# First-projection weights issued by SyncE, and weight conversions in half as many pieces, in an eight-core state-space block

**Profiler page.** One profiled execution on the slowest core, in us unless ns is written; L12 is line 12 of the kernel. 1 busy time (PEld: TensorE's weight loads), 2 busy tenths in 40 slices (PEclk: granted clock), 3 DMA queues, 4 the chain that ended last, 5 costly groups with the idle time before them and its releaser, 6 DMA issues.

```text
span 3427.8 us, 59026 instructions; the slowest of 8 cores (3379.8 to 3427.8 us)
## 1 busy us (share of the span) xinstructions
PE 2297.9 (67%) x22112; PEld 1609.9 (47%) x22112; DVE 2152.5 (63%) x1830; ACT 1764.9 (51%) x2972; POOL 595.4 (17%) x836
## 2 busy tenths in 40 slices
PE   5132344336744486998777997877996948859667
PEld 4121122224532364575455574465663635737566
DVE  2055346536665684898977899867999349880010
ACT  2153346425544563868754967836866428551222
POOL 2011111011211121222111221111220201202222
PEclk9566677668877698999798998998997979969888
DMA  8557444655744367454366463665462553515655
GB/s 140 79 110 159 83 89 108 90 114 129 182 102 103 109 177 185 156 164 146 117 137 190 146 174 105 156 162 173 152 174 64 154 158 126 154 49 168 201 185 179
DMA packets 322570, 475.36 MB, mean 139 GB/s; under 512 B 102810, under 2 KB 232314, under 8 KB 322162
## 3 DMA queue, kind: packets, MB, share of 16 engines
q0 software_dynamic: 207584, 365.02, 40.0%
q1 hardware_dynamic: 114708, 106.57, 12.4%
HBM read 468.15 MB, written 71.34 MB: 157 GB/s over the span
## 4 chain that ended last, share of the span: by engine, by line
PE 40%; issue 27%; DMA 14%; ACT 10%; DVE 6%; POOL 2%; SPq 1%; ACTq 0%; DVEq 0%; POOLq 0%
PE PB L1487 15%; PE PB L1534 9%; PE SB L1442 5%; DMA wp_sb<-d_wp 5%; ACT dA L1191 4%; PE PB L1571 3%; PE FB L1365 3%; DMA fw<-d_win 2%; PE FB L1394 2%; DMA d_qv<-qv 2%; DVE U L852 1%; DMA XS<-d_xs 1%; ACT L1191 1%; PE PB L1542 1%; DMA hT<-d_yg 1%
## 5 line engine op out<-in xcount | busy, mean ns | idle before, releaser
L852 DVE TENSOR_TENSOR_SCAN U<-dA,U 128x3088 bf16<-128x3088 f32 (+1 forms) x192 | 1128.1, 5875 | 359.1 <-ACT dA L1191 358.9
L1191 ACT ACTIVATE dA<-DX,Aq 128x384 f32<-128x384 f32 (+1 forms) x1536 | 742.1, 567 | 104.5 <-DVE U L852 75.0
L1487 PE MATMUL PB<-wp_sb,hT 128*128 128x256 bf16 x5120 | 613.2, 280 | 128.0 <-DMA wp_sb<-d_wp 85.1
L1487 PEld LDWEIGHTS PB<-wp_sb,hT 128*128 128x128 bf16 x5120 | 510.3, 100 | 211.5 <-issue 139.5
L686 POOL DMA_DIRECT2D wp_sb<-d_wp x432 | 325.5, 754 | 1518.2 <-PE PB L1534 786.7
L1534 PE MATMUL PB<-xnP,wp_sb 128*128 128x384 bf16 (+1 forms) x3072 | 526.2, 318 | 60.0 <-ACT hT L1285 38.5
L1365 PE MATMUL FB<-fxn,fw 128*128 128x384 bf16 (+3 forms) x1328 | 264.5, 350 | 329.6 <-DMA fw<-d_win 258.1
L1534 PEld LDWEIGHTS PB<-xnP,wp_sb 128*128 128x128 bf16 x3072 | 307.3, 101 | 226.7 <-issue 83.0
L1365 PEld LDWEIGHTS FB<-fxn,fw 128*128 128x128 bf16 x1328 | 132.7, 105 | 436.0 <-issue 383.7
L869 DVE TENSOR_TENSOR U<-U,bcC_sb 128x3072 bf16<-128x3072 bf16 (+1 forms) x192 | 302.2, 1574 | 48.7 <-DMA bcC_sb<-d_rows 48.5
L1442 PE MATMUL SB<-U,eye 128*128 128x384 bf16 (+1 forms) x1536 | 276.8, 340 | 64.7 <-DVE U L869 64.2
(11 more groups left out here) (148 smaller groups left out, 2304.5 us busy)
## 6 DMA issues: line engine op xcount, KB each, us to landing
wp_sb<-d_wp POOLq DMA_DIRECT2D x432, 512.0 KB, 5.0
fw<-d_win POOLq DMA_DIRECT2D x160, 256.0 KB, 5.0
wp_sb<-d_qv POOLq DMA_DIRECT2D x72, 512.0 KB, 4.7
d_wp<-wp POOLq DMA_DIRECT2D x40, 512.0 KB, 14.7
d_xs<-xs SPq DMA_DIRECT2D x64, 192.0 KB, 3.7
XS<-d_xs SPq DMA_DIRECT2D x64, 192.0 KB, 4.7
cw_sb<-d_cw POOLq DMA_DIRECT2D x80, 120.0 KB, 4.5
fxr<-x SPq DMA_DIRECT2D x16, 512.0 KB, 5.4
```

Of the source, the lines that this page charges most:

```text
L852: ve.tensor_tensor_scan(out=u, data0=dA[:, p % 2, 0:8 * (T + 2)], data1=u, initial=0.0, op0=ALU.mult, op1=ALU.add).then_inc(*at("scan", p))
L1191: a = ac.activation(out=seg(dA, p % 2, T)[:, 4 * h + j, 2:T + 2], in_=DX[:, g % 2, 0:T], func=AF.Exp, scale=Aq[:, col:col + 1])
L1487: m = te.matmul(out=PB[:, b, q2 * 256:(q2 + 1) * 256], lhsT=lhs(pc * 8 + kk, j), rhs=w[:, kk * 256:(kk + 1) * 256], start=(pc == 0 and kk ...
```

**Starting point.**

| | before |
|---|---|
| time, median of 3 (lowest, highest) | 3430.24 us (3411.94, 3434.88) |
| profiled execution, its own time | 3429.34 us |
| its span, slowest core (fastest core) | 3427.8 us (3379.8) |
| granted TensorE clock, by core | 0.833 to 0.840 |
| PE busy | 2297.9 us, 67% |
| DVE busy | 2152.5 us, 63% |
| ACT busy | 1764.9 us, 51% |
| POOL busy | 595.4 us, 17% |
| DMA | 475.36 MB; q0 (GpSimd's) 207584 packets, 40.0%; q1 (SyncE's) 114708 packets, 12.4% |

**Task.**

```python
def mamba(x):                       # ED = 2048, N = 16 states, K = 15 taps, R = 64
    xin, z = split((layernorm(x) * gamma + beta) @ W_in.T + b_in)
    xc = silu(causal_depthwise_conv(xin, conv_w) + conv_b)
    dt_low, Bm, Cm = split(xc @ W_x.T)
    delta = softplus(dt_low @ W_dt.T + b_dt)
    h = h * exp(delta * A) + delta * Bm * xc       # step by step over the tokens
    y = (sum_n(h * Cm) + xc * D_param) * silu(z)
    return x + y @ W_out.T + b_out

x = x + mamba(layernorm(x))
x = x + ffn(layernorm(x))           # 1024 -> 4096 -> 1024, exact gelu, low-rank terms from tokens 1 to 16
x = x + attention(layernorm(x))     # 16 heads, blocks of 64 tokens
x = x + ffn(layernorm(x))           # the same weights again
```

**Patch.** The bfloat16 copies `d_wp` and `d_qv` are laid out in two parts of 1024 instead of four of 512, so that a conversion has 256 pieces instead of 512, and so has each load of it. `cw` has two slots instead of three; at most three conversions are under way instead of four. `vsb` shares the buffer of `usb`. The tables of `plan_order` have other numbers, and the order of the instructions on every engine is a new one.

```diff
-NCW = 3
-NK = 4
+NCW = 2
+NK = 3
...
-    BIAS = {"SP": {"F": 12.875, "S": -9.056, "P": -21.136},
-            "POOL": {"F": 18.256, "P": 21.0, "S": 36.008},
...
+    BIAS = {"SP": {"F": 44.03, "S": 7.513, "P": -36.296},
+            "POOL": {"F": 24.089, "P": 32.922, "S": 46.229},
...
-    nc = bass.Bass("TRN2", target_bir_lowering=False, dynamic_dma_scratch_size=4096)
+    nc = bass.Bass("TRN2", target_bir_lowering=False)
...
-    d_wp = dram("d_wp", [40, 4, 128, 512], BF16, "Internal")
+    d_wp = dram("d_wp", [40, 2, 128, 1024], BF16, "Internal")
...
-    vsb = sb("vsb", [128, TM], BF16)
+    vsb = usb
...
-    d_qv = dram("d_qv", [12, 4, 128, 512], BF16, "Internal")
+    d_qv = dram("d_qv", [12, 2, 128, 1024], BF16, "Internal")
...
+    def front_weights(sy, k):
+        for i, (kind, c) in enumerate(FT[k]):
+            n = 32 * (k - 1) + i
+            sl = n % NFW
+            if n >= NFW:
+                pk, pi = divmod(n - NFW, 32)
+                sy.wait_ge(*sv("fm", pk + 1, *FT[pk + 1][pi]))
+            else:
+                sy.wait_ge(*sv("fm", 0, *(("z", sl) if sl < 3 else ("x", 15))))
+                sy.wait_ge(*sv("wz" if sl < 3 else "wx"))
+            if k == 1:
+                sy.wait_ge(*sv("wx" if kind == "x" else "wz"))
+            sy.dma_start(out=fw[:, sl, :], in_=d_win[c if kind == "x" else 16 + c, :, :]).then_inc(*at("fw%d" % sl, k, i, by=16))
+            yield k, 0.4
+            if kind == "x":
+                m = 16 * (k - 1) + c
+                if m >= NCW:
+                    sy.wait_ge(*sv("fm", 1 + (m - NCW) // 16, "c", (m - NCW) % 16))
+                if k == 1:
+                    sy.wait_ge(*sv("cx"))
+                sy.dma_start(out=cw[:, m % NCW, :], in_=d_cw[c, :, :]).then_inc(*at("cw%d" % (m % NCW), k, c, by=16))
+                yield k, 0.4
...
+            w = front_weights(sy, k) if k else iter(())
+            for n in range(NFW + NFW // 2 if k else 0):
+                yield next(w)
             for c in range(16 if k else 0):
                 yield from xs_store(c)
+                for n in range(3):
+                    y = next(w, None)
+                    if y is not None:
+                        yield y
...
-        for k in range(1, NCH):
-            for i, (kind, c) in enumerate(FT[k]):
...
-                gp.dma_start(out=fw[:, sl, :], in_=d_win[c if kind == "x" else 16 + c, :, :]).then_inc(*at("fw%d" % sl, k, i, by=16))
-                yield k, 0.6
...
-                    gp.dma_start(out=cw[:, m % NCW, :], in_=d_cw[c, :, :]).then_inc(*at("cw%d" % (m % NCW), k, c, by=16))
-                    yield k, 0.6
...
             gp.dma_start(out=psrc(kind, m, d_wp, d_qv),
-                         in_=psrc(kind, m, h_wp, h_qv).rearrange("p (a t) -> a p t", a=4)).then_inc(*at("wk%d" % (i % NK), i, by=16))
-            yield 0, 0.6
+                         in_=psrc(kind, m, h_wp, h_qv).rearrange("p (a t) -> a p t", a=2)).then_inc(*at("wk%d" % (i % NK), i, by=16))
+            yield 0, 2.0
...
-            gp.dma_start(out=wp[:, sl, :].rearrange("p (a t) -> p a t", a=4),
+            gp.dma_start(out=wp[:, sl, :].rearrange("p (a t) -> p a t", a=2),
```

More of the change, by code:

```diff
@@ L97, in plan_order @@
     SHIFT = {"F": -1.0, "S": 0.0, "P": 1.0}
-    BIAS = {"SP": {"F": 12.875, "S": -9.056, "P": -21.136},
-            "POOL": {"F": 18.256, "P": 21.0, "S": 36.008},
[L100 to L108, removed]
+    BIAS = {"SP": {"F": 44.03, "S": 7.513, "P": -36.296},
+            "POOL": {"F": 24.089, "P": 32.922, "S": 46.229},
+            "DVE": {"F": -11.618, "S": 4.11, "P": -81.498},
+            "ACT": {"F": 15.339, "S": 16.244, "P": -115.738},
+            "PE": {"F": -29.096, "S": -110.982, "P": -102.382}}
+    MARGIN = {"SP": {"F": 0.142, "S": 0, "P": 4.344},
+              "POOL": {"F": 7.921, "P": 0, "S": 25.047},
+              "DVE": {"F": 0.491, "S": 0, "P": 0},
+              "ACT": {"F": 0, "S": 0.252, "P": 0},
+              "PE": {"F": 0, "S": 0.898, "P": 0}}
+    WINDOW = {"SP": 0.164, "POOL": 0.122, "DVE": 2.079, "ACT": 4.783, "PE": 0.061}
     pos = {}
@@ L147, in plan_order @@
                     extra = 1.3 if (st["set"] is not None and table[e] is not None and st["set"] != table[e]) else 0.0
-                    cand.append((t, pos[(e, s)][i] + 0.0355 * extra, s, extra))
+                    cand.append((t, pos[(e, s)][i] + 0.0041 * extra, s, extra))
             if not cand:
```

**After the run.** Faster: a run takes 3.8% less time than it did.

| | before | after |
|---|---|---|
| time, median (lowest, highest), same chip | 3432.21 us (3411.94, 3434.88), 4 runs | 3301.8 us (3271.47, 3309.71), 4 runs |
| ratio, 95% interval | | 0.9624 [0.9572, 0.9677] |
| profiled execution, its own time | 3429.34 us | 3300.26 us |
| its span, slowest core | 3427.8 us | 3298.7 us |
| PE, DVE, POOL busy | 2297.9, 2152.5, 595.4 us | 2311.6, 2153.5, 441.7 us |

What follows compares the result with a forecast made beforehand. The prediction took the kernel to be starved early by GpSimd's single issue order, with TensorE waiting and VectorE paying for it. 3430 us less 155 us (six tenths of 258.1) gave 3275 us, range 3190 to 3400 us.

Steps and rivals of the forecast that it cites:

- Reading the idle time with no releaser as descriptors of a small scratch not yet free: GpSimd ahead of 52 weight conversions: 525.1 and 73.9 us idle, some 11.5 us each, read as waiting for descriptor room.
- First-projection loads stand behind the conversions, and TensorE waits 258.1 us for them: GpSimd's issue order: first-projection weight loads queue behind the second-stage weight conversions, and TensorE waits 258.1 us for them.
- Six tenths of those 258.1 us come back, and one tap slot less costs little: TensorE's waits for first-projection weights: 155 us of 258.1 regained; one tap slot less counted among small additions.
- Moving the loads to SyncE as part of the gain: First-projection loads taken off GpSimd, so they no longer stand behind conversions; adds 240 issues on SyncE, called small.
- Half the pieces as a help to conversions: GpSimd's conversions: half the pieces, with more scratch, would let several be under way; no separate size given.
- The sum: Whole kernel: 3430 us less 155 us, six tenths of TensorE's 258.1 us of waits, gives 3275 us.
- its steady state after about 1000 us: After about 1000 us TensorE and VectorE are both near 0.84 busy and gain nothing.
- The way to the slower side: SyncE's order: waiting weight loads delay the recurrence, about 1 us per 80 tap loads, 3510 us; slower by over 1%: 0.07.

**Why the prediction was about right in its time and wrong in half of its reasons.**

**The cause.** What the measured 130 us come from is the scratch for GpSimd's descriptors. With 4096 bytes GpSimd stood still for 599.0 us ahead of 52 conversions (the second stage's weights, float32 to bfloat16) and never issued one before the last had landed. With 15360 bytes and nothing else of the change (apart from a shared buffer that makes room), 35 of the 52 are issued while another is under way, the idle time is 26.4 us and the ratio to the time before 0.9412 [0.9335, 0.9489], better than the 0.9624 of the whole change. With the old scratch and the old layout (512 pieces) put back on the new kernel the ratio is 1.005 [1.001, 1.009]: there the rest of the change earns nothing without the scratch.

**Reading the idle time with no releaser as descriptors of a small scratch not yet free** was right. It is shown by those two runs. It was the most useful line of the profile: 525.1 us with "issue" as the releaser. A wait of the program for an earlier conversion is shown with its name, as in the kernel after (278.7 us, "DMA d_wp<-wp").

**First-projection loads stand behind the conversions, and TensorE waits 258.1 us for them** was right: with the scratch alone, and GpSimd still the issuer, the wait is 47.2 us.

**Six tenths of those 258.1 us come back, and one tap slot less costs little:** this was the step that failed. TensorE's wait did not fall, it rose to 327.4 us in 49 pieces. SyncE stood 578.2 us at the wait for one of two tap slots, and the weights behind it in the same order started late. With three slots TensorE's wait is 156.8 us, and the ratio 0.9461 [0.934, 0.9581]; with GpSimd as the issuer, otherwise like after, two slots gave 1.05 and three 0.9748.

**Moving the loads to SyncE as part of the gain** was right, but the two slots hid it. With three tap slots, the larger scratch, 256 pieces and the new tables, the ratio is 0.9748 [0.9672, 0.9824] when GpSimd issues the loads and 0.9461 [0.934, 0.9581] when SyncE does: 2.9% for the move. With two slots the kernel with the loads on SyncE is no clear gain over the scratch alone: 0.9373 [0.928, 0.9467] with the new tables against 0.9412 with GpSimd as the issuer, three slots and the old tables, both with 512 pieces. SyncE, three slots and 512 pieces together were not tried, and neither was the one conversion slot less on its own.

**Half the pieces as a help to conversions** was wrong too. Alone under way, a conversion in 256 pieces lands in 22.8 us and one in 512 in 14.0 us, and the DMA share is 0.16 against 0.29. Putting 512 pieces back in the kernel after gives 0.9373 instead of 0.9624; on the kernel with the larger scratch alone, going to 256 pieces gives 0.9728 instead of 0.9412. The prediction counted pieces. What fits the measurements is over how many DMA engines one transfer is spread, 4 or 2; the number of packets did not even change (340490 in the kernel after with either layout).

**The sum.** 3275 us was forecast and 3302 measured, 130 us less than before where 155, six tenths of 258.1, were forecast. That the size came out near is luck, for a wait that in the event grew is not how it came about: a larger gain by the scratch (5.9% alone) was cut by the pieces (2.5%), and of the rest the move of the loads gained and the two slots lost. The prediction also took the kernel to be in its steady state after about 1000 us. Before the change it was not: between 1000 and 1500 us VectorE was busy for 365.2 of the 500 us, and after it for 417.1. With 380.4 against 496.5 us between 250 and 1000 us and 75.6 against 53.8 us ahead of that, VectorE had done 146.2 us more work by 1500 us, which at the 0.854 busy of the stretch from 2000 to 2500 us is 171 us of time, more than the 130 that arrived.

**What did not arrive** went at the end. The last scan starts 218 us earlier and the span ends 129 us earlier, since 432 us are left after it instead of 343. The new tables do this: put alone into the kernel before they leave 420 us, in a time that is 1% longer. With the old tables and the scratch alone the last scan starts at 2915.8 us with 339 us left. Whether the old tables would leave the new kernel faster was not tried.

**The way to the slower side** was that a weight load which waits for its slot in SyncE's order holds back the stores and loads of the recurrence, at about 1 us for each of 80 tap loads, 3510 us in all. It named the right place and not the victim that the runs show: the loads held back were the first-projection weights behind the taps. SyncE's 578.2 us of standing still cost the kernel 1.7% by the medians, and at most some 3%. The 3510 us were not reached, but the same two slots in GpSimd's order cost more than that: 3627.9 us.

**What to carry to other kernels.**

In this kernel idle time with no releaser ahead of DMA instructions that GpSimd issues, about as long as one transfer takes to land, meant that its descriptors had no room. Where a profile shows the same, try a larger scratch before anything else is moved: that one argument gained 5.9% here. Look at the outermost dimension of a transfer's access patterns as well: four parts instead of two landed in 14.0 us instead of 22.8 us, and larger pieces were no help. And when loads of two kinds are issued in one order, the one with fewer slots holds up the other: with two tap slots instead of three the kernel took 1.7% longer where SyncE issued both, and some 7% where GpSimd did. Not tried: conversions with the 128 partitions as the outermost dimension on both sides. By the rule of the Trainium skill's page "DMA: Bandwidth & Descriptors" ("Why a DMA increments its semaphore by 16 and not by 1") they would use all 16 engines, and they need no other layout in HBM.

**What the runs showed of the hardware that was not expected.**

- With 4096 bytes of scratch one conversion at a time was under way, with either layout: one every 23 us of 22.8 us landing (256 pieces), and one every 14.3 us of 14.0 us landing (512 pieces), where nothing else ran. That half the pieces did not let two run together would follow if each engine's share of descriptors is what counts, since half as many engines take them; this is argued, not shown.
- The combination of the small scratch and 256 pieces is far worse than either fault, in otherwise the same kernel: 3932.6 us, against 3469.0 us for small scratch with 512 pieces and 3301.8 us for 256 pieces with the large scratch. A slow transfer cost most where transfers did not overlap.
- More room is not free at the start. With the larger scratch alone the taps' own copy landed in 101.8 us instead of 17.7, and VectorE did 47.9 us of work in the first 250 us instead of 75.6. Up to four conversions were then under way at once, which is the likely reason; no run takes it apart.
